# First layer of a four-layer kernel: masked values by GpSimd in three buffers, importances turned in the opening, one-hots of 64 places, another order of VectorE's work

## What was changed

- Values: ScalarE copies them out of PSUM, GpSimd makes the masked blocks, in three buffers instead of two; the next values in PSUM wait for ScalarE's copy alone.
- Own importances: TensorE turns them for all batches in the opening (32 small transposes), and `keep` loses its first operation.
- One-hots: 64 places instead of 128, so half the elements each, eight buffers instead of four, twice the small matmuls, and lists of twice the size.
- Order on VectorE: `heads_normed` stands ahead of the counting, `keep` ahead of `decide`; in the opening GpSimd normalizes 3 of each 8 tiles.

```diff
-        OH_FROM, OH_EACH = 10, 4
+        OH_FROM, OH_EACH, OH_BUFS = 10, 4, 8
...
-        vblk = [in_l2(4, 128) for _ in range(2)]
+        vblk = [in_l2(4, 128) for _ in range(3)]
...
@@ GpSimd
             for c in range(4):
                 pool.wait_ge(g_var, c + 1)
                 pool.tensor_tensor(rstd_all[:, 8 * c:8 * c + 8], ve_all[:, 8 * c:8 * c + 8], half[:, 0:8], ALU.pow).then_inc(g_pow, 1)
+                pool.wait_ge(g_pow, c + 1)
+                for t in range(8 * c + 5, 8 * c + 8):
+                    last = pool.tensor_scalar(xn_all[:, t, :], x_sb[:, t, :], mv_all[:, t, 0:1], rstd_all[:, t:t + 1], ALU.subtract, ALU.mult)
+                last.then_inc(g_xnp, 1)
...
+            def value_blocks(c):
+                pool.wait_ge(a_va, c + 1)
+                need(pool, a_o, c - 2)
+                pool.tensor_tensor(vblk[c % 3][0:KEEP], vals[c % 2][0:KEEP].unsqueeze(1).to_broadcast([KEEP, 4, 128]),
+                                   C["vsel"][0:KEEP, :].rearrange("p (j d) -> p j d", d=128), ALU.mult).then_inc(a_vbe, 1)
...
                     key_blocks(t + 1)
+                    value_blocks(t + 1)
@@ ScalarE, keys_out
                 act.activation(kselT[c % 2], PS[7][:, 128:128 + KEEP], ACT.Identity, bias=L["bk"]).then_inc(a_kse, 1)
+                need(act, a_vbe, c - 1)
+                act.activation(vals[c % 2][0:KEEP], PS[7][0:KEEP, 0:128], ACT.Copy).then_inc(a_va, 1)
@@ VectorE
-                for t in range(8 * c, 8 * c + 8):
+                for t in range(8 * c, 8 * c + 5):
...
-                own = impc[:, p, n:n + 1]
-                link(dve.scalar_tensor_tensor(junk[:, 0:128], row[:, n * 128:(n + 1) * 128], 1.0, ident, ALU.mult, ALU.mult, accum_out=own))
+                own = own_all[:, 2 * c + n:2 * c + n + 1]
...
-                    need(dve, b_ohu, n - OH_EACH + 1)
-                    dve.tensor_tensor(oh[n % OH_EACH], spread(lo16[:, i, b, :].unsqueeze(2), E0, 128), spread(iota16.unsqueeze(1), E0, 128),
+                    need(dve, b_ohu, n - OH_BUFS + 1)
+                    dve.tensor_tensor(oh[n % OH_BUFS], spread(lo16[:, i, b, :].unsqueeze(2), E0, 64), spread(iota16[:, 0:64].unsqueeze(1), E0, 64),
                                       ALU.is_equal).then_inc(b_oh, 1)
-
-            def value_blocks(c):
-                dve.wait_ge(a_kse, c + 1)
-                dve.wait_ge(a_B, c + 1)
-                need(dve, a_o, c - 1)
-                dve.tensor_tensor(vblk[c % 2][0:KEEP], PS[7][0:KEEP, 0:128].unsqueeze(1).to_broadcast([KEEP, 4, 128]),
-                                  C["vsel"][0:KEEP, :].rearrange("p (j d) -> p j d", d=128), ALU.mult).then_inc(a_vbe, 1)
...
-                link(dve.tensor_scalar(hi, pos, 128.0, None, ALU.is_ge))
-                for c in range(2, CT):
-                    link(dve.scalar_tensor_tensor(hi, pos, 128.0 * c, hi, ALU.is_ge, ALU.add))
...
+                link(dve.tensor_scalar(hi, pos, 64.0, None, ALU.is_ge))
+                for c in range(2, 2 * CT):
+                    link(dve.scalar_tensor_tensor(hi, pos, 64.0 * c, hi, ALU.is_ge, ALU.add))
...
+                for a in range(2):
+                    link(dve.tensor_tensor(eq8[:, :, a, :], ..., ALU.is_equal))
+                    link(dve.tensor_tensor(lists16[:, :, a, :, 0], eq8[:, :, a, :], ..., ALU.mult))
+                    link(dve.tensor_scalar(lists16[:, :, a, :, 1], eq8[:, :, a, :], C["pidx"], None, ALU.mult))
@@ VectorE, the loop over t
                 shifted(t, 0)
+                if t == 0:
...
+                    link(dve.tensor_copy(scT_f, PS[6][:, 0:256]))
+                if t >= 2:
+                    heads_normed(t - 2)
...
-                if t >= 2:
-                    heads_normed(t - 2)
                 shifted(t, 1)
                 if t >= 2:
                     added(t - 2)
-                if t + 1 < B:
-                    value_blocks(t + 1)
+                if t + 2 < B:
+                    keep(t + 2, 0)
+                    keep(t + 2, 1)
                 if 2 * t < ROUNDS:
                     decide(2 * t)
...
-                if t + 2 < B:
-                    keep(t + 2, 0)
-                    keep(t + 2, 1)
@@ TensorE
+            def own(k, to):
+                pe.wait_ge(g_row, 2 * k + 2)
+                for n in range(8):
+                    last = pe.transpose(to[:, n:n + 1], rows_all[0:1, (8 * k + n) * 128:(8 * k + n + 1) * 128], ident[0:1, 0:1])
+                last.then_inc(g_own, 1)
...
                     for e in range(E0):
-                        last = pe.matmul(LISTS[:, e * CT * 2:(e + 1) * CT * 2], oh[n % OH_EACH][:, e, :], lists_rhs[:, i, b, e, :],
-                                         start=False, stop=False, skip_group_check=True)
+                        for a in range(2):
+                            last = pe.matmul(LISTS[64 * a:64 * a + 64, e * CT * 2:(e + 1) * CT * 2], oh[n % OH_BUFS][:, e, :], lists_rhs[:, i, b, e, a, :],
+                                             start=False, stop=False, skip_group_check=True)
...
-                need(pe, a_vbe, c)
-                need(pe, a_kse, c)
+                need(pe, a_va, c)
...
-                    pe.wait_ge(g_row, TILES // 4)
-                    pe.wait_ge(g_sm, 9)
+                    pe.wait_ge(g_sm, 4)
```

More of the change, by code:

```diff
@@ L215, in program @@
         pos, hi = carve(256), carve(256)
-        eq4 = carve(256, CT)
+        eq8 = carve(256 * CT).bitcast(BF16).rearrange("p (j a c) -> p j a c", a=2, c=CT)
         lo16 = carve(128).bitcast(BF16).rearrange("p (i b e) -> p i b e", b=B, e=E0)
-        lists16 = carve(128 * CT * 2).bitcast(BF16).rearrange("p (j k w) -> p j k w", k=CT, w=2)
-        lists_rhs = lists16.rearrange("p (i b e) k w -> p i b e (k w)", b=B, e=E0)
+        lists16 = carve(256 * CT * 2).bitcast(BF16).rearrange("p (j a k w) -> p j a k w", a=2, k=CT, w=2)
+        lists_rhs = lists16.rearrange("p (i b e) a k w -> p i b e a (k w)", b=B, e=E0)
         iota16, zero16 = carve(64).bitcast(BF16), carve(64).bitcast(BF16)
@@ L223, in program @@
         oh_t = fresh[:, :]
-        oh = [fresh[:, n * E0 * 64:(n + 1) * E0 * 64].bitcast(BF16).rearrange("p (e s) -> p e s", s=128) for n in range(OH_EACH)]
+        oh = [fresh[:, n * E0 * 32:(n + 1) * E0 * 32].bitcast(BF16).rearrange("p (e s) -> p e s", s=64) for n in range(OH_BUFS)]
         in_l2 = arena(regions["l2"], width("l2"))
         PT0 = in_l2(H0, 256)
-        vblk = [in_l2(4, 128) for _ in range(2)]
-        qT, oT0 = [in_l2(256) for _ in range(2)], [in_l2(256) for _ in range(2)]
+        vblk = [in_l2(4, 128) for _ in range(3)]
+        qT = [in_l2(256) for _ in range(2)]
         in_qk = arena(qk_t, 4 * HEADS * HD)
@@ L241, in program @@
         junk, junk3 = in_l1(256), in_l1(3, 256)
-        impc, cnt, rank = in_l1(2, 2), in_l1(2, 4), in_l1(2, 2)
+        cnt, rank = in_l1(2, 4), in_l1(2, 2)
         mx0 = [in_l1(H0) for _ in range(2)]
         slots = in_l1(E0 * CT * 2)
+        oT0 = [in_l2(256), in_l1(256)]
+        vals = [in_qk(128), carve(128)]
+        own_all = carve(TILES)
         lgT = [oh_t[:, n * 512:(n + 1) * 512] for n in range(2)]
@@ L254, in program @@
         g_sm, g_ex, g_sct, g_bv = sem("g_softmax"), sem("g_exps"), sem("g_scores_turned"), sem("g_bias")
+        g_own, g_ownc, g_xnp, g_id = sem("g_own_turned"), sem("g_own_out"), sem("g_normed_pool"), sem("g_ident16")
         a_order = sem("a_order")
-        a_sel, a_A, a_qe, a_xse, a_B, a_kse, a_kb, a_vbe = (sem("a_" + n) for n in (
-            "kept", "queries_kept", "queries_out", "kept_out", "values_keys", "keys_out", "key_blocks", "value_blocks"))
+        a_sel, a_A, a_qe, a_xse, a_B, a_kse, a_kb, a_va, a_vbe = (sem("a_" + n) for n in (
+            "kept", "queries_kept", "queries_out", "kept_out", "values_keys", "keys_out", "key_blocks", "values_out", "value_blocks"))
         a_s, a_sub, a_exp, a_pt, a_pte, a_o, a_nrm, a_out, a_x, a_bias = (sem("a_" + n) for n in (
@@ L279, in sp_rows @@
             sp.wait_ge(g_xn, TILES // 4)
+            sp.wait_ge(g_xnp, 4)
             sp.dma_start(rows_v[:, :, 0:D], xn_all[:, :, :]).then_inc(rows_out, 16)
@@ L306, in pool_layer0 @@
             key_blocks(0)
+            value_blocks(0)
             pool.wait_ge(g_bv, 3)
@@ L341, in logits_out @@
                 act.activation(lgT[n], PS[2 + n][:, :], ACT.Copy).then_inc(g_lgT, 1)
+            act.wait_ge(ident_in, 16)
+            act.activation(ident16[:, :], ident, ACT.Copy).then_inc(g_id, 1)
             act.wait_ge(w_in["l0"], 16)
@@ L390, in act_layer0 @@
             act.activation(ex_all, lg_all, ACT.Exp).then_inc(g_ex, 1)
-            act.wait_ge(ident_in, 16)
-            act.activation(ident16[:, :], ident, ACT.Copy).then_inc(g_ex, 1)
             for t in range(B):
@@ L421, in normed @@
                         last.then_inc(g_xn, 1)
+                last.then_inc(g_xn, 1)
             def keep(c, n):
@@ L469, in decide @@
                     dve.wait_ge(a_qe, (r + 1) // 2 + 2)
+                else:
```

(50 more changed lines are left out.)

## The program it belongs to

```python
x = L0_attn_x                                  # (16, 256, 128)
xn = _layernorm(x)
x = x + _L0_attn_ref(xn, ...) + _L0_ffn_ref(xn, ...)
...                                            # three more layers, not touched

# _L0_attn_ref: 16 heads of 8, only k = 76 kept keys of each batch of 256
h = jnp.maximum(x @ wi1.T + bi1, 0.0)
importance = (h @ wi2.T + bi2)[..., 0]
_, top_idx = jax.lax.top_k(importance, k)
scores = jnp.einsum('bhqd,bhkd->bhqk', Q, K) / math.sqrt(hd)   # masked to the kept keys
out = jnp.einsum('bhqk,bhkd->bhqd', softmax(scores), V) ... @ wo.T + bo

# _L0_ffn_ref: each of 8 experts takes the 512 tokens with the highest scores
scores = jax.nn.softmax(xt @ wg, axis=-1)
top_scores, sel = jax.lax.top_k(scores.T, CAPACITY)
routed = xt[token_idx] * top_scores            # gated MLP of each expert, scattered back
```

## Where the time went without the edit

| | before |
|---|---|
| median of 3 runs | 2398.11 us (2397.52 to 2398.91) |
| the profiled execution | 2397.89 us, span 2396.1 us |
| TensorE busy | 2093.6 us (87%) |
| VectorE busy | 1485.0 us (62%) |
| ScalarE busy | 1123.8 us (47%) |
| GpSimd busy | 854.9 us (36%) |
| mean granted clock of TensorE | 0.937 |

### Profiler output for the unedited kernel

The page is one execution under the profiler, slowest core; times in us unless marked ns, Lnnn a source line. Parts: engine busy times, 40 slices in busy tenths (PEclk is TensorE's granted clock), DMA queues, the critical chain, the costliest instruction groups (busy, mean ns, idle before and its releaser), DMA issues.

```text
span 2396.1 us, 47726 instructions
## 1 busy us (share of the span) xinstructions
PE 2093.6 (87%) x15920; PEld 1566.4 (65%) x15936; DVE 1485.0 (62%) x4338; ACT 1123.8 (47%) x3584; POOL 854.9 (36%) x1386
## 2 busy tenths in 40 slices
PE   4666666719999999999999999999997999999998
PEld 2444444416777777777777766666665777777776
DVE  6777775316656666656666654555555777777776
ACT  3333223214545444445445445545554556555654
POOL 1000005454544444444444431111113445444444
PEclk8888778959999999999999989999998999999999
DMA  4000001550000000000000000000000000000001
GB/s 151 1 1 1 1 1 36 150 124 8 2 1 2 1 2 1 2 1 2 1 2 2 2 1 0 0 0 0 0 0 1 2 2 2 2 2 2 2 2 36
DMA packets 32070, 32.67 MB, mean 14 GB/s; under 512 B 5489, under 2 KB 30193, under 8 KB 31089
## 3 DMA queue, kind: packets, MB, share of 16 engines
q1 hardware_dynamic: 26224, 25.63, 3.2%
q0 software_dynamic: 5632, 4.33, 1.4%
HBM read 21.43 MB, written 8.52 MB: 12 GB/s over the span
## 4 chain that ended last, share of the span: by engine, by line
PE 67%; issue 17%; DVE 6%; ACT 4%; POOL 3%; DMA 2%; POOLq 1%; DVEq 0%; SPq 0%; ACTq 0%
PE bank L1197 8%; PE bank L1186 6%; PE bank L1123 5%; PE bank L1172 4%; PE bank L1169 4%; PE bank L1219 4%; PE bank L1166 3%; PE bank L1108 2%; PE bank L1110 2%; PE bank L1109 2%; PE bank L1189 2%; PE bank L1585 2%; PE bank L1607 2%; PE bank L1609 2%; PE bank L1608 2%
## 5 line engine op out<-in xcount | busy, mean ns | idle before, releaser
L1481 POOL TENSOR_TENSOR work<-work 128x128 f32<-128x128 f32 (+1 forms) x1048 | 503.3, 511 | 731.9 <-DVE work L1379 731.9
L1259 ACT ACTIVATE work<-bank,work 128x128 f32<-128x128 f32 x524 | 191.8, 366 | 622.2 <-DVE work L1368 622.2
L1374 DVE COPY work<-bank 128x384 f32<-128x384 f32 x520 | 281.9, 547 | 31.5 <-PE bank L1197 3.6
L1260 ACT ACTIVATE work<-bank,work 128x256 f32<-128x256 f32 x524 | 247.1, 472 | 0.0
L1197 PE MATMUL bank<-w_const,work 128*128 128x128 f32 x1560 | 228.1, 282 | 0.4 <-POOL work L1481 0.4
L1367 DVE TENSOR_REDUCE work<-bank 128x1 f32<-128x128 f32 x524 | 149.4, 285 | 109.3 <-PE bank L1172 102.7
L1368 DVE TENSOR_REDUCE work<-bank 128x1 f32<-128x256 f32 x524 | 216.4, 413 | 0.1
L1197 PEld LDWEIGHTS bank<-w_const,work 128*128 128x128 f32 x1560 | 166.1, 141 | 45.8 <-issue 39.2
L1400 DVE COPY work<-bank 128x512 f32<-128x512 f32 x136 | 94.0, 691 | 163.9 <-PE bank L1118 156.9
L1186 PE MATMUL bank<-work 128*64 128x256 f32 x1032 | 168.3, 404 | 0.6 <-DVE work L1400 0.6
L1278 ACT ACTIVATE work<-bank 128x512 f32<-128x512 f32 x266 | 162.4, 610 | 6.4 <-PE bank L1110 6.4
(11 more groups left out here) (326 smaller groups left out, 5015.9 us busy)
## 6 DMA issues: line engine op xcount, KB each, us to landing
w_l<-in_l SPq DMA_DIRECT2D x1, 3210.5 KB, 10.7
w_l<-in_l SPq DMA_DIRECT2D x1, 3080.0 KB, 17.8
w_f<-in_f SPq DMA_DIRECT2D x1, 3072.0 KB, 14.0
x_sb<-in_x SPq DMA_DIRECT2D x4, 512.0 KB, 5.9
normed_rows<-work SPq DMA_DIRECT2D x1, 2048.0 KB, 9.3
residual<-x_sb SPq DMA_DIRECT2D x1, 2048.0 KB, 9.4
qk<-in_qk SPq DMA_DIRECT2D x2, 1024.0 KB, 15.4
x_sb<-residual SPq DMA_DIRECT2D x4, 512.0 KB, 6.1
```

The source lines that it names most:

```text
L1260: act.activation(pr[g % 4][:, Q1], scored(i, g)[:, Q1], ACT.Exp, bias=nmx[:, g % 4, 1:2], accum_out=sm[:, g % 4, 1:2]).then_inc(s_ex.s, 1)
L1374: dve.tensor_copy(pt[g % 4], PS[2 + g % 2][:, 0:384]).then_inc(s_te.s, 1)
L1481: ins = pool.tensor_tensor(w, w, spread(rc[:, g % 4, q:q + 1], w.shape[1]), ALU.mult)
```

## Measured

Change in run time: -3.1%.

| | before | after |
|---|---|---|
| median of 4 runs | 2398.51 us | 2323.29 us (2320.26 to 2326.18) |
| the profiled execution | 2397.89 us, span 2396.1 us | 2320.93 us, span 2319.0 us |
| ratio, 95% interval | 1 | 0.9687 [0.967, 0.9703] |
| mean granted clock of TensorE | 0.937 | 0.949 |

The change took 75.2 us off. The page after, part 1, shows how little of that is work that went away: VectorE is busy 16 us less over the whole span, TensorE 5 us less, and GpSimd is busy 31 us more.

A forecast was written before the change was run, and what follows sets the result against it. The prediction took one loop through VectorE and TensorE in the first layer's sixteen steps to set the pace. Savings of 35 + 44 + 6 + 4 - 1 = 88 us gave 2310 us, range 2295 to 2328.

The forecast's parts named there:

- The main cause: First layer's steps: VectorE waits 4.40 us a step for the heads, since the masked values have two buffers.
- Who makes the copy: First layer's steps: with GpSimd making the masked values in a third buffer, the ranking fills VectorE's wait.
- Steps 2 to 8: First layer: about 16.1 us a step instead of 21.1, close to VectorE's work; 7 x 5.0 = 35 us saved.
- Steps 10 to 13: First layer: halved one-hots save 4.6 us a step, the wait goes; 18 us instead of 29.0, 4 x 11 = 44.
- Step 9: First layer: the larger lists, 5 us of added work, take back about what the step gains.
- The smaller terms: First layer: steps 0 and 1 give 6 us, the opening 4; the last masked values cost 1 to 2.
- the 88 us of the sum: Whole kernel: 35 + 44 + 6 + 4 - 1 = 88 us saved; the other layers stay.
- The gather: End of first layer: GpSimd's gather issues outlast the last two steps, so only gains up to step 14 count.
- The strongest way to end slower: Loop stays closed through heads, scores, GpSimd's blocks; lists (5 us), one-hot matmuls (8 us) give about 2405 us; slower: 0.02.

## Review

### Why the prediction was right, and where its terms were off

The prediction was 2310 us, range 2295 to 2328; the measured 2323.29 us lies in it, 13 us slower than the likeliest case.

**The main cause.** The prediction named VectorE's wait of 4.40 us in each step for the heads of the step as the cost: its masked copy of the values had two buffers, and all later work stood behind it in VectorE's queue. That is right, and it carries some 45 of the 75 us. VectorE's idle time in steps 2 to 8 fell from 40.2 to 8.8 us, 31.4 of the 33.3 us saved in them. Taken into the kernel before by itself, the ranking moved ahead of the copy took the time from 2398.80 to 2353.66 us, and a third buffer by itself from 2400.75 to 2353.11 us. Either part goes at the same wait and brings 45 to 48 us of the 75. In the changed kernel neither is needed alone: with two buffers it took 2327.17 us and with the ranking late 2329.19 us, against 2323.29.

**The other 30 us.** They don't come from the halved one-hots: with one-hots of 128 places the changed kernel took 2324.91 us, 75.8 us less than the kernel before beside it (2400.75), where the ranking moved alone saved 45.1. Half of the 30 us lie in steps 10 to 13, where that kernel needs 85.0 us and the one with the ranking moved alone 100.8. There TensorE waited for VectorE to divide the heads, which stood behind four one-hots of 4.63 us: 16.4 us in the four steps before, 17.4 with the ranking moved alone, 16.1 with the third buffer alone, 2.1 in the changed kernel, which divides first. The prediction doesn't name this wait. That the order of the division brings these 15.8 us is read from the waits; no run moved it alone. Some 5 us more lie in steps 2 to 8 (115.3 against 120.1) and 3 in the opening (the spans of these two profiled runs differ by 24.8 us in all); which part of the change brings them stays open, as the importances turned in the opening and the copy of the values by ScalarE have no run of their own.

**Who makes the copy.** The prediction said that GpSimd with a third buffer lets the ranking fill the wait. The third buffer and the early ranking do; GpSimd isn't needed. With the masked values made by VectorE again, behind the ranking, the kernel took 2316.99 us. Half of what this gains up to the first gather lies behind the start of step 14 (11.4 us instead of 14.7 to the gather); steps 2 to 8 gain nothing (114.5 us and 114.7).

**Steps 2 to 8, 35 us forecast, 33.3 measured** (16.4 us a step instead of 16.1). The prediction took 1.3 us a step off VectorE's work (15.4 to 14.1 us), 9 in seven, and put the steps close above it; VectorE's busy time fell by 1.9 only, from 107.8 to 105.9 us. It left out that GpSimd's products and VectorE's ranking run at the same time: in step 3 VectorE's operation with two inputs in SBUF took 1.39 us beside GpSimd's copy, and 0.48 us alone. The Trainium skill, "SBUF — State Buffer", section "Who interferes with whom", says that a VectorE instruction with two SBUF inputs contends with a GpSimd instruction that reads SBUF, that one with at most one SBUF input, outside the modes that use both ports, does not, and that the shared pair of ports is an exclusive lock. The trace agrees: the counting operation of the ranking, with one SBUF input, took 0.47 us beside GpSimd's product as without it. The lost work was worth little time. With two buffers GpSimd's product fell behind the ranking and VectorE was busy 98.5 us, as the prediction had it, but the seven steps took 112.2 us; with VectorE making the masked values they took 114.5, against 114.7.

**Steps 10 to 13, 44 forecast, 46.4 measured.** The forecast was the one-hots' 4.6 us a step, 18.4, and VectorE's wait for the heads, 26.7 us in the four steps of the kernel before. Neither came as put down, and that the sum is near is in part luck. The one-hots of 64 places saved 15.3 us: with 128 places the four steps took 85.0 us instead of 69.7. The ranking moved alone saved 15.3 us, and the third buffer alone 13.7. The rest, 15.8 us, goes with TensorE's wait for the divided heads, which the forecast didn't have. In all, VectorE's idle time there fell from 30.6 to 2.7 us and its busy time from 85.5 to 67.1 us.

**Step 9: the step of the sum that failed.** The prediction let it come out even, with 5 us for the larger lists. It took 28.3 us instead of 24.4. With lists for 128 places it takes 19.5 us: the step did gain 4.9 us, as foreseen, but the larger lists cost 8.8 us where 5 were put down. VectorE's groups in the changed kernel, 205 to 218 us, show two products where one stood before, of as many elements each, and slower:

```profile
L529 DVE TENSOR_TENSOR work<-work,w_const 128x1024 bf16<-128x1024 bf16 x2 | 4.9, 2428 | 0.1
L530 DVE TENSOR_SCALAR work<-work,w_const 128x1024 bf16<-128x1024 bf16 x2 | 2.7, 1366 | 0.1
```

With lists for 128 places, read from float32 (VectorE's timeline of that run):

```profile
206.07 1.33 DVE L527 TENSOR_TENSOR work<-work,w_const 128x1024 bf16<-128x1024 f32 x1
207.44 0.80 DVE L528 TENSOR_SCALAR work<-work,w_const 128x1024 bf16<-128x1024 f32 x1
```

2 x (2428 + 1366) ns = 7.6 us stand against 2.1 us. The halved one-hots of the change are thus worth next to nothing on the whole: with 128 places the kernel took 2324.91 us. Whether the type or the interleaved layout makes the products slow wasn't measured by itself.

**The smaller terms.** The opening and steps 0 and 1 gave 2.5 + 3.4 us where 4 + 6 were forecast. From the start of step 14 to the first gather 2.7 us were lost, against 1 to 2: GpSimd's last masked values, ahead of the gathers, took 1.28 us as foreseen, and its last key blocks started 11.4 us behind the start of step 14 instead of 9.9. Together with step 9 these terms make up most of the difference between the 88 us of the sum and the 77.1 us of the profiled spans. The part behind the first gather, which the change doesn't touch, is 1.9 us longer in the profiled run; runs of the changed kernel lie between 2320.3 and 2326.2 us.

**The gather.** The prediction said that only what is gained up to step 14 counts, since 32 issues of gathers on GpSimd outlast the last two steps. The traces bear it out: the first gather came 79.0 us earlier (301.69 instead of 380.68), and the experts' first VectorE work also 79.0 us earlier (344.62 instead of 423.62):

```profile
344.62 1.66 DVE L896 TENSOR_SCALAR work<-work 128x128 f32<-128x128 f32 x8 [11.82 <-POOLq L165]
```

**The strongest way to end slower** was a loop that stays closed through GpSimd's copies, at 2405 us. The two costs it names, 5 and 8 us, would give 2411 us with nothing gained, so 2405 holds some 6 us of gain that it doesn't name. With two buffers, where GpSimd's copy has to wait for the heads of the step (3.57 us in step 3), the kernel takes 2327.17 us: the loop didn't close, as the heads use that copy only in the following step.

### What to carry to other kernels

When an in-order engine that sets the pace waits in each round for a late result, look first at what stands behind that wait and doesn't depend on it: moving 3.4 us of ranking ahead of it brought 45 us of the 75 with no new buffer and no other engine. Remedies for one wait don't add up, so price each alone before building all. Then look for the next engine that waits on the same queue: here TensorE stood 16.4 us in four steps for a short division behind the one-hots. An operation moved to GpSimd isn't free for VectorE when both read SBUF at that time, and smaller pieces in one stage have to be paid against larger tables in another: here 15.3 us less against 8.8 us more.

### What the runs showed of the hardware

- A VectorE operation on 128x256 with two SBUF inputs took up to 1.39 us instead of 0.48 beside GpSimd's 76x512 product. One on 128x1 took 0.47 instead of 0.16 beside GpSimd's 128x256 sum and ended with it (103.48 and 103.46 us), so there the cost went by GpSimd's instruction and not by VectorE's size.
- In the changed kernel with two buffers, steps 2 to 6 took either 15.04 or 17.55 to 17.63 us, with 14.2 and 14.3 us of VectorE's work in the two looked at here. In one of the shorter (105.85 to 120.89 us) TensorE's granted clock was 1.00 throughout. In the longer one behind it the clock was 1.00 up to 132 us, then 0.60 in the mean of the next 3 us and 0.50 (1.2 GHz) after, while TensorE was busy throughout, as the windows view shows; VectorE waited 2.4 us for the scores.

```profile
128.00:132.00 4.00, 2.23 (x30) 1.82 (x32) 3.93 (x7) 3.76 (x7) 0.69 (x1) 1.00 0.00 0
132.00:135.00 3.00, 3.00 (x40) 1.90 (x35) 2.57 (x15) 0.20 (x1) 0.00 (x0) 0.60 0.00 0
135.00:138.44 3.44, 3.44 (x29) 1.46 (x21) 1.01 (x7) 0.00 (x0) 1.25 (x2) 0.50 0.02 5
```
